# FFN projects raw Gelu values with its norm applied at the addition; first attention reordered

## What was changed

In layer 1's FFN the Gelu values are no longer normalised before they are turned: `hidden_y` goes, TensorE turns the raw values a step after fc, and the projection's result is multiplied by the token's factor when it is added to x (`ffn_add`). The mean's share, the factor times the mean times the column sums of the ternary weight, is added apart by GpSimd (`mean_part`), with the column sums from eight products with ones (`column_sums`). Both halves of a tile have a bank of their own (4 and 7), and the first fills of the second attention all use bank 6. The steps go from 12 to 10, with two slots woven in where there were four.

In layer 0 the constants are loaded after x and the fc weight ahead of `w_out0`; the sum over the fc weight moves ahead of the softmax, and the casts of the FFN's input behind parts of it; ternary weights are made by one VectorE pass and a Sign on ScalarE; the second norm (`normal1`) goes from VectorE to ScalarE, with its bias multiplied by GpSimd (`batch_root`); GpSimd also casts the identity and mask. TensorE's products of `m_products` and the first `ffn_0` change their order to suit.

The diff, cut to its core (declarations, addresses, and some waits are left out):

```diff
--- before.py
+++ after.py
@@ -225,11 +230,12 @@
-        SLOTS_AT = {8: (0,), 9: (1,), 10: (2,), 11: (3,)}
+        WCOL_STEP = 5
+        SLOTS_AT = {8: (0,), 9: (1,)}
...
-        BANK_OF = [7 - n % 2 if n < PREPARED else 6 for n in range(len(FILL))]
+        BANK_OF = [6] * len(FILL)
...
@@ -312,22 +318,13 @@
         def y1_bank(b):
-            return bank[(7, 4, 5, 5)[b]]
+            return bank[(7, 4, 5, 6)[b]]
...
         def out0_bank(b):
...
-        def norm1(engine, b):
-            for t in (2 * b, 2 * b + 1):
-                ins = engine.tensor_scalar(y1[:, b, t % 2, :], x[:, b, t % 2, :], mv[:, t, 0:1], tok[:, 0, t:t + 1],
-                                           ALU.subtract, ALU.mult)
-            return ins
...
         def _(sp):
-            sp.dma_start(cst[:, 0:C_QC], const[:, 0:C_QC]).then_inc(ld["cst"], 16)
...
@@ -335,11 +332,12 @@
+                    sp.dma_start(cst[:, 0:C_QC], const[:, 0:C_QC]).then_inc(ld["cst"], 16)
...
+            sp.dma_start(nat_fc[:, :, :], w_fc).then_inc(ld["fc"], 16)
...
-            sp.dma_start(nat_fc[:, :, :], w_fc).then_inc(ld["fc"], 16)
...
@@ -403,6 +401,11 @@
+            def sign(n, w, out, done):
+                act.wait_ge(tern_in, n + 1)
+                nc.scalar.activation(out, w, ACT.Sign, bias=neg_magic[:, 0:1]).then_inc(done, 1)
...
@@ -431,14 +434,20 @@
-            for b in range(B):
-                whole_x(b)
+            whole_x(0)
+            whole_x(1)
+            whole_x(2)
...
+            whole_x(3)
+            sign(0, nat_ffn0[:, :, :], ffn0T[:, :, :], tern0)
+            act.wait_ge(ld["cst"], 16)
+            nc.scalar.activation(ones_r[:, :], cst[:, C_ONE:C_ONE + P], ACT.Copy).then_inc(ones_done, 1)
...
+            sign(1, nat_fc[:, :, :], fcT[:, :, :], tern_fc)
...
@@ -456,6 +465,14 @@
             def weights_hi(first, end):
...
+            def normal1(b):
+                act.wait_ge(nb_done, b + 1)
+                for t in (2 * b, 2 * b + 1):
+                    ins = nc.scalar.activation(y1[:, b, t % 2, :], x[:, b, t % 2, :], ACT.Identity, bias=tok[:, 3, t:t + 1],
+                                               scale=tok[:, 0, t:t + 1])
+                ins.then_inc(y1_done, 1)
...
             def tokens_hi(b):
...
@@ -489,13 +506,8 @@
-                                         hidden_bank(t, half)[:, :].rearrange("p (k n) -> p k n", k=4),
+                                         hidden_bank(half)[:, :].rearrange("p (k n) -> p k n", k=4),
...
-            def hidden_y(t):
-                act.wait_ge(f_norm, t + 1)
-                nc.scalar.activation(ffn_h[t][:, :], ffn_h[t][:, :], ACT.Identity, bias=ffac[:, t, 4:5],
-                                     scale=ffac[:, t, 3:4]).then_inc(f_y, 1)
...
             def probs(n):
...
@@ -532,20 +544,27 @@
+            normal1(0)
...
+            normal1(1)
...
             for step in range(STEPS):
-                hidden_hi(step - 3, 0)
-                if 0 <= step - 2 < TILES:
-                    hidden_y(step - 2)
-                hidden_hi(step - 3, 1)
+                hidden_hi(step - 1, 0)
+                hidden_hi(step - 1, 1)
...
+                if step < B - 1:
+                    tokens_hi(step + 1)
+                empty(FILLS_IN.get(step, ()))
+                if step < B - 2:
+                    normal1(step + 2)
+                if step == 1:
+                    sign(2, nat_proj[:, :, :], projT[:, :, :], tern_proj)
...
-                if step in (0, 2, 3):
-                    tokens_hi(max(step, 1))
-                empty(FILLS_IN.get(step, ()))
+                if step == WCOL_STEP:
+                    act.wait_ge(wcol_full, 1)
+                    nc.scalar.activation(wcol[:, :], bank[6][:, 0:DIM], ACT.Copy).then_inc(wcol_done, 1)
...
@@ -592,8 +611,16 @@
             def batch_root(b):
-                root(tok[:, 0:2, 2 * b:2 * b + 2], (3, 4, 5, 7)[b])
+                own = slice(2 * b, 2 * b + 2)
+                root(tok[:, 0:2, own], b + 3)
+                pool.wait_ge(root_out, b + 3)
+                pool.tensor_tensor(tok[:, 3, own], tok[:, 3, own], tok[:, 0, own], ALU.mult).then_inc(nb_done, 1)
+            pool.wait_ge(ld["cst"], 16)
+            pool.tensor_copy(ident_b[:, :], ident)
+            for j in range(4):
+                ins = pool.tensor_copy(mask_b[:, j, :], cst[:, C_MASK:C_MASK + P])
+            ins.then_inc(const_done, 1)
...
@@ -634,11 +661,22 @@
             def tile_root(t):
-                root(ffac[:, t:t + 1, 1:2], 7 + t if t else 6)
+                root(ffac[:, t:t + 1, 1:2], t + B + 3)
+            def mean_part(t):
+                if t == 0:
+                    pool.wait_ge(wcol_done, 1)
+                pool.wait_ge(f_add, t + 1)
+                pool.tensor_tensor(mcol[:, :], wcol[:, :], ffac[:, t, 4:5].to_broadcast([P, DIM]), ALU.mult).then_inc(mean_made, 1)
+                pool.wait_ge(mean_made, t + 1)
+                part = x[:, t // 2, t % 2, :]
+                pool.tensor_tensor(part, part, mcol[:, :], ALU.add).then_inc(f_mean, 1)
+                pool.wait_ge(f_mean, t + 1)
+            batch_root(3)
...
-            batch_root(3)
...
@@ -662,6 +700,8 @@
+                if n - 4 < TILES:
+                    mean_part(n - 4)
...
@@ -705,11 +746,6 @@
-            dve.wait_ge(ld["cst"], 16)
-            dve.tensor_copy(ident_b[:, :], ident)
-            for j in range(4):
-                ins = dve.tensor_copy(mask_b[:, j, :], cst[:, C_MASK:C_MASK + P])
-            ins.then_inc(const_done, 1)
...
@@ -728,24 +764,13 @@
-            def ternary(w, out, inverse):
-                link(dve.tensor_scalar(w, w, inverse, 1.0, ALU.mult, ALU.min))
-                link(dve.tensor_scalar(w, w, -1.0, MAGIC, ALU.max, ALU.add))
-                return dve.tensor_scalar(out, w, -MAGIC, None, ALU.add)
-            dve.wait_ge(sum_out, 1)
-            link(dve.tensor_scalar(winv[:, 0:1], bank[5][:, 0:1], 1.0 / (DIM * DIM), 1e-5, ALU.mult, ALU.add))
-            link(dve.reciprocal(winv[:, 0:1], winv[:, 0:1]))
-            ternary(nat_ffn0[:, :, :], ffn0T[:, :, :], winv[:, 0:1]).then_inc(tern0, 1)
-            for b in range(B):
-                dve.wait_ge(full_done, b + 1)
-                dve.tensor_copy(xT[0][:, :, SEQ * b:SEQ * b + SEQ],
-                                yT_full[:, b, :].rearrange("p (k t) -> p k t", k=KC)).then_inc(x_hi, 1)
...
+            def rounded(w, inverse):
+                dve.tensor_scalar(w, w, inverse, MAGIC, ALU.mult, ALU.add).then_inc(tern_in, 1)
...
@@ -760,12 +785,26 @@
+            def high_part(b):
+                dve.wait_ge(full_done, b + 1)
+                dve.tensor_copy(xT[0][:, :, SEQ * b:SEQ * b + SEQ],
+                                yT_full[:, b, :].rearrange("p (k t) -> p k t", k=KC)).then_inc(x_hi, 1)
+            dve.wait_ge(sum_out, 2)
+            link(dve.tensor_scalar(winv[:, 0:1], bank[5][:, 0:1], 1.0 / (DIM * DIM), 1e-5, ALU.mult, ALU.add))
+            link(dve.reciprocal(winv[:, 0:1], winv[:, 0:1]))
+            rounded(nat_ffn0[:, :, :], winv[:, 0:1])
+            high_part(0)
...
+            for b in range(1, B):
+                high_part(b)
...
             def weight_scale(n, ps):
...
@@ -775,7 +814,7 @@
-            ternary(nat_fc[:, :, :], fcT[:, :, :], winv[:, 1:2]).then_inc(tern_fc, 1)
+            rounded(nat_fc[:, :, :], winv[:, 1:2])
...
             def add0(b):
...
@@ -791,17 +830,16 @@
+                dve.tensor_scalar(tok[:, 3, own], mean[:, own], -1.0, None, ALU.mult)
...
-            def normal1(b):
-                dve.wait_ge(root_out, (3, 4, 5, 7)[b])
-                norm1(dve, b).then_inc(y1_done, 1)
+            def hidden_scale(b):
+                dve.wait_ge(root_out, b + 3)
...
-                link(dve.tensor_tensor(c[:, own], c[:, own], f1[:, own], ALU.mult))
-                dve.tensor_scalar(ffac[:, own, 0], c[:, own], wscale[:, 1:2], None, ALU.mult).then_inc(f_fac, 1)
+                dve.scalar_tensor_tensor(ffac[:, own, 0], c[:, own], wscale[:, 1:2], f1[:, own], ALU.mult, ALU.mult).then_inc(f_fac, 1)
...
             def tokens_lo(b):
...
@@ -832,19 +873,19 @@
             def hidden_factors(t):
-                dve.wait_ge(root_out, 7 + t if t else 6)
+                dve.wait_ge(root_out, t + B + 3)
...
             def hidden_lo(t, half):
...
-                dve.tensor_tensor(hT[t % 2][1][:, 4 * half:4 * half + 4, :], hidden_bank(t, half)[:, :].rearrange("p (k n) -> p k n", k=4),
+                dve.tensor_tensor(hT[t % 2][1][:, 4 * half:4 * half + 4, :], hidden_bank(half)[:, :].rearrange("p (k n) -> p k n", k=4),
...
             def ffn_add(t):
...
-                dve.tensor_tensor(x[:, t // 2, t % 2, :], x[:, t // 2, t % 2, :], bank[5][:, 0:DIM],
-                                  ALU.add).then_inc(f_add, 1)
+                part = x[:, t // 2, t % 2, :]
+                dve.scalar_tensor_tensor(part, bank[5][:, 0:DIM], ffac[:, t, 3:4], part, ALU.mult, ALU.add).then_inc(f_add, 1)
...
```

(119 more changed lines are left out.)

## What the kernel has to compute

```python
def reference(...):
    x = L0_attn_seq
    xn = _layernorm(x, axis=-1)
    x = x + _L0_attn_ref(xn, ...) + _L0_ffn_ref(xn, ...)   # memory tokens and 2 tokens in a segment; ternary FFN weight
    xn = _layernorm(x, axis=-1)
    x = x + _L1_attn_ref(xn, w_qkv, w_o) + _L1_ffn_ref(xn, w_fc, w_proj)
    return x

def _L1_ffn_ref(x, w_fc, w_proj):
    def ternarize_weights(w):
        gamma = jnp.mean(jnp.abs(w))
        return jnp.sign(jnp.round(w / (gamma + EPS))) * gamma
    def bitlinear(x, w):
        xn = layer_norm(x)                 # over the 256 inputs, then over the 1024 hidden values
        x_hat = xn + stop_gradient(absmax_quant(xn) - xn)
        w_hat = w + stop_gradient(ternarize_weights(w) - w)
        return jnp.einsum('bsd,od->bso', x_hat, w_hat)
    h = jax.nn.gelu(bitlinear(x, w_fc), approximate=False)
    return bitlinear(h, w_proj)
# _L1_attn_ref: 32 query heads, 4 key heads of 64, rotary positions, causal softmax, output product
```

## Where the time went without the edit

| | before |
|---|---|
| median of three runs | 412.43 us |
| profiled execution, its time | 411.61 us |
| its span | 409.8 us |
| TensorE (PE) busy | 369.4 us, 90% |
| VectorE (DVE) busy | 310.9 us, 76% |
| ScalarE (ACT) busy | 251.9 us, 61% |
| GpSimd (POOL) busy | 272.2 us, 66% |

### One profiled run, no edit

How to read it: one execution, slowest core, us unless ns; L and a number is a source line. 1 busy time by engine, 2 the same in 40 slices (tenths; PEclk the granted TensorE clock), 3 DMA queues, 4 the chain that set the end, 5 groups by cost and what they waited for, 6 DMA issues and landing times.

```text
span 409.8 us, 8388 instructions
## 1 busy us (share of the span) xinstructions
PE 369.4 (90%) x2860; PEld 344.7 (84%) x2860; DVE 310.9 (76%) x693; ACT 251.9 (61%) x803; POOL 272.2 (66%) x225
## 2 busy tenths in 40 slices
PE   3968593399889999999999999999999999999995
PEld 1645582379879999999999999999999999998985
DVE  3776786876768777877877788787778778787883
ACT  1142354267768877575767767586776767677671
POOL 3350437346597999998776989767698886777000
PEclk9986798599999999999999999999999999999999
DMA  7994011412331443554443474344347433433200
GB/s 262 417 417 189 0 26 27 103 26 53 78 78 41 115 97 87 136 130 97 99 108 86 101 168 119 92 95 111 87 104 166 118 95 90 111 80 93 78 0 27
DMA packets 34219, 45.15 MB, mean 110 GB/s; under 512 B 5505, under 2 KB 25986, under 8 KB 33794
## 3 DMA queue, kind: packets, MB, share of 16 engines
q1 hardware_dynamic: 34032, 44.62, 40.3%
q10 hardware_dynamic: 146, 0.00, 0.0%
HBM read 13.14 MB, written 1.05 MB: 35 GB/s over the span
## 4 chain that ended last, share of the span: by engine, by line
PE 78%; DVE 9%; ACT 6%; POOL 2%; issue 2%; DMA 2%; SPq 0%; DVEq 0%; POOLq 0%
PE bank L1228 17%; PE bank L1191 13%; PE bank L962 12%; PE bank L1139 12%; PE bank L1248 11%; PE bank L1194 3%; PE bank L1109 2%; DMA wq0T<-in_L_attn_w_qkv_dram 2%; PE bank L980 2%; PE bank L1155 1%; PE bank L972 1%; PE bank L1081 1%; DVE hT_lo L841 1%; POOL qkvT_lo L588 1%; DVE y L323 1%
## 5 line engine op out<-in xcount | busy, mean ns | idle before, releaser
L507 ACT ACTIVATE bank<-bank,neg_max 128x256 f32<-128x256 f32 (+1 forms) x256 | 101.2, 396 | 6.7 <-DVE neg_max L869 6.6
L516 ACT ACTIVATE probT_hi<-bank 128x512 fp32r<-128x512 f32 x96 | 57.5, 599 | 73.3 <-PE bank L962 73.1
L869 DVE TENSOR_REDUCE neg_max<-bank 128x2 f32<-128x512 f32 (+1 forms) x96 | 66.0, 687 | 32.5 <-PE bank L1194 32.4
L1228 PE MATMUL bank<-probT_hi,v 128*128 128x256 f32 x384 | 76.6, 296 | 0.5 <-DVE oT_lo L897 0.5
L623 POOL TENSOR_TENSOR rope_b<-turned,cst 128x512 f32<-128x512 f32 x36 | 46.7, 1297 | 40.0 <-DMA turned<-raw 39.8
L1191 PE MATMUL bank<-kT,qT 128*128 128x256 f32 (+1 forms) x512 | 73.2, 275 | 0.0
L885 DVE TENSOR_TENSOR prob<-bank,rsum 128x512 f32<-128x512 f32 x96 | 66.3, 691 | 3.3
L1191 PEld LDWEIGHTS bank<-kT,qT 128*128 128x128 f32 x512 | 66.6, 192 | 0.0
L891 DVE TENSOR_TENSOR probT_lo<-bank,probT_hi 128x512 fp32r<-128x512 f32 x96 | 65.2, 680 | 0.5 <-ACT probT_hi L516 0.4
L1228 PEld LDWEIGHTS bank<-probT_hi,v 128*128 128x128 f32 x384 | 58.8, 190 | 3.2 <-issue 1.9
L962 PE MATMUL bank<-cst,prob 128*128 128x128 f32 x384 | 57.8, 273 | 1.4 <-DVE prob L885 1.4
(11 more groups left out here) (151 smaller groups left out, 740.3 us busy)
## 6 DMA issues: line engine op xcount, KB each, us to landing
turned<-raw SPq DMA_DIRECT2D x144, 64.0 KB, 2.0
qT<-split_hi SPq DMA_DIRECT2D x64, 128.0 KB, 2.4
qT<-split_lo SPq DMA_DIRECT2D x64, 128.0 KB, 2.4
wq0T<-in_L_attn_w_qkv_dram SPq DMA_DIRECT2D x4, 512.0 KB, 8.7
wout<-in_L_attn_w_out_dram SPq DMA_DIRECT2D x4, 512.0 KB, 11.4
nat_qkv<-in_L_attn_w_qkv_dram SPq DMA_DIRECT2D x2, 1024.0 KB, 19.9
nat_o<-in_L_attn_w_o_dram SPq DMA_DIRECT2D x1, 2048.0 KB, 22.0
kT<-split_hi SPq DMA_DIRECT2D x16, 128.0 KB, 2.4
```

Source lines behind the costliest of these rows:

```text
L507: ins = nc.scalar.activation(own, own, ACT.Exp, bias=neg_max[it % 2][:, first + j:first + j + 1], accum_out=sums[it % 2][:, first + j:firs ...
L516: nc.scalar.activation(probT[0][:, n % 4, :], bank[2 + n % 2][:, :], ACT.Copy).then_inc(t_hi, 1)
L869: dve.tensor_reduce(neg_max[n // UNITS % 2][:, unit_columns(n % UNITS)], score_bank(n)[:, :].rearrange("p (h k) -> p h k", h=heads), AX.X, ...
L1228: ins = pe.matmul(group_bank(), v[b % 2][:, DH * z:DH * z + P], p, start=m == 0, stop=m == last)
```

## Timing with the edit

Change in run time: -1.1%.

The changed kernel takes 407.06 us, the median of seven runs (406.71 to 408.79), beside 410.98 us (410.29 to 413.91) for the kernel before: a ratio of 0.9894, with a 95% interval of 0.9867 to 0.9921. It is faster by 1.1%, where 396 us, between 390 and 404, was forecast.

What follows compares the result with a forecast made beforehand. The prediction took TensorE as the bound, starved at the start and gapless from 150 us, so savings at the start would reach the end: 412.4 - 10 - 2.5 - 2 - 4.5 + 2.3 = 395.7, predicted as 396 us, between 390 and 404.

Steps and rivals of the forecast that it cites:

- The step that failed: From 150 us on TensorE is busy without a gap, so what the start saves should arrive at the end.
- The lead of the start: Time saved ahead of the second attention's slots: gap, half clock, small waits and first attention, less column sums; 16.7 us net.
- The first attention: Layer 0: casts and a sum no longer stand ahead of the softmax, bringing its transposes forward; counted at 4.5 us.
- 13.3 us gap from 60 to 80 us: TensorE's idle time before the second attention settles; 10 us of it were to be taken back.
- half clock behind it: TensorE's granted clock falling to 0.50 in the stretch from 60 to 80 us; some 2.5 us to be regained.
- The column sums: Eight added products at 292 ns for the mean's share in layer 1's FFN; a cost of 2.3 us.
- The rival: VectorE still waits for GpSimd's roots, the gap stays, 7 us of GpSimd's added work don't fit: 421 us; slower 0.04.

## Review

### Why the prediction was wrong

**The main cause.** The change made everything ahead of the second attention's slots 15.9 us shorter, and 11.3 us of that lead was lost again, most of it to two operations on GpSimd. The same change put these two operations per tile, which add the mean's share to x, into GpSimd's queue, 0.61 and 0.74 us and 1.5 together with the gaps beside them, and put them between the rotations of queries and keys at the one stretch where that queue had nothing to spare. With the mean's share left out the kernel took 400.16 us, and with the same operations put five blocks later, nothing left out, 401.26 us; the change itself took 407.06. (The kernel before took 412.38 us beside the first two and 410.98 beside the third; as ratios to it, 0.9706, 0.9728 and 0.9894.)

**The step that failed** was the sentence that TensorE is busy without a gap from 150 us on, so what the start saves should arrive at the end. The sum had no term for GpSimd's sixteen operations. The row it was read from says, in the same line, that GpSimd was busy for 46.91 of those 50 us. A gapless TensorE only means that its suppliers kept up with the time they had. Start TensorE 16 us earlier and the suppliers need to be 16 us earlier as well. For the rotation of a block and two low parts of weights GpSimd needs 8.97 us where TensorE asks for a block in 8.0, and with the mean's share 10.47. In the kernel before TensorE came late enough for that not to show. A start 5.0 us earlier, by the first attention's part of the change alone, lost nothing, and one 14.6 us earlier, without the mean's share, lost 2.0.

**The lead of the start** was forecast at 16.7 us net and came as 15.9, but not term by term. The first attention was counted at 4.5 us; alone, with the second norm left on VectorE, it brings 5.0 in every slot and a ratio of 0.9852. Of the 13.3 us gap from 60 to 80 us 10 were to come back, and 2.5 of the half clock behind it. The hidden transposes do lose nearly all of their wait (0.5 us for 16.9), but TensorE still waits 3.7 us for the first tile's addition, which stands behind a root of GpSimd, and newly 2.9 us for the first attention's last sum, and the mean clock from 70 to 80 us is 0.83. The column sums were counted at 8 x 292 ns = 2.3 us and take 0.96 us on the chain of waits (86.83 to 87.79 us). The mean duration of a product counts its overlap with the next; in a row of products the distance of the starts counts. In Perfetto Trace Analysis, section Identifying the Most-Contended Engine, the Trainium skill says that the busy share of products is no good measure of how near the engine is to its limit, since they are pipelined. These rows show a narrower thing: the durations of the eight, 283 ns each, sum to 2.3 us, while their busy time together is 1.1 us and they stand 0.96 us on the chain; how near the engine was to its limit no run here shows.

**The rival was half right.** It said that GpSimd's sixteen new operations would not fit, 7 of about 10 us, and that VectorE would still wait for each root, so that the old gap stays, 421 us in all (412.4 + 7 + 2.3 is 421.7). The first half is what happened, and its price was near: without these operations 7.7 us came off. The second half mostly did not, so GpSimd ate most of a gain and made no loss. That the kernel is faster by over 1%, to which 0.90 was given, came true only just (1.1%, between 0.8 and 1.3%).

**The waits cost twice.** TensorE idled 6.25 us between 140 and 180 us, and after its waits it ran for a while at the lower of its two clock levels: the mean granted clock was 0.83 and 0.67 in two windows of 10 us, another 1.7 + 3.3 = 5.0 us of work. What of it reached the end is read at the eight score products of slot 21, which start at 178.30 us in the kernel before and at 170.93 in the changed one. There 8.6 of the 15.9 us were gone, and the chain that ended last had run through GpSimd from 101 to 166 us, so the first slow stretch, beside that chain, set nothing. The other 2.7 us went behind this start, where TensorE had no wait left and a mean clock of 0.67: the eight products took 1.97 us, and 1.11 us in the kernel without the mean's share, also after a wait but at full clock. So a wait of a supplier is to be priced with the slow stretch behind it, unless a later wait swallows that.

**GpSimd as the place for elementwise work.** VectorE's low part of 128x512 elements takes 0.68 us, with one input in a PSUM bank, and GpSimd's takes 1.29. The GPSIMD Engine Reference of the Trainium skill, section Engine selection, advises VectorE for such work and names GpSimd about two times slower for operations with two inputs; the trace agrees with 1.9.

**What stays open.** Of the lead 1.8 to 2.2 us are lost at slots 21 and 22 even with the mean's share left out or put later. The chain of waits runs there through GpSimd's rotations up to some 153 us and then for some 10 us through the queue that issues transfers, with eight issues of 0.62 us each for keys ahead of the queries that are needed; which of the two is the cause was not tried. With three low parts of weights taken earlier in GpSimd's queue besides, the kernel took 398.86 us, 2.4 us less than without that (the profiled executions differ by 1.3), of which the traces show only 0.4 in the slots concerned.

### What to carry to other kernels

A gapless engine is no proof that time saved ahead of it arrives: look in the same stretch at the engine that supplies it, set its time per unit against the time in which the consumer asks for one, and ask what it does when the consumer comes earlier. When a change takes work off the critical chain by handing it to another queue, put it where that queue has room; here the same sixteen operations cost 7.7 us where they were first put (ratios to the kernel before of 0.9894 with them and 0.9706 without), and five blocks later about 1 us by the medians (401.26 and 400.16 us), with intervals that overlap.

### What the runs showed of the hardware that was not expected

After waits of 2.4 and 3.2 us, TensorE's mean granted clock was 0.83 and 0.67 in the windows in which it went on, so that it ran for a part of them at 1.2 in place of 2.4 GHz. Without the mean's share one such wait was left, 1.7 us (8.20 of 10 us busy from 160 to 170 us), and the clock stayed at 1.00 in that window and the next. What of the waits made the difference the runs do not show.

Sign on ScalarE over 128x2048 elements took 2.00 and 2.04 us, where each of the two VectorE passes that it replaced took 1.23. No table load stands beside the Sign of the projection's weights at 59.80 us, though it comes between Gelu passes: the whole profile has three, one at the start, one at 35.02 us ahead of the first Gelu, and one for the second softmax.
